# A graph attention kernel: slot sums by a tree of additions, list loads from ScalarE, unchecked tile numbers

## What was changed

Four edits, all in the attention rounds. The 9-way strided reduction over slots becomes three halving additions in place and one addition into the running sums, which are now shrunk in place instead of into a ninth row. The lists are loaded by ScalarE behind its exponentials, not by SyncE; the list is extended by the first round's chunks so that the next layer's first lists are loaded by the last round. VectorE loads the tile's number after the gathered rows have landed, without a bounds check and without the semaphore that told it that the list was there. The maxima and the destination terms lie beside the running sums in one tensor, and one Exp runs ahead of ScalarE's loop.

```diff
@@ GpSimd, chunk_gathers
                             take(pool, ell_landed[u // LISTED], 16)
-                            pool.sem_inc(tile_known, 1)
                         take(pool, rows_free)
@@ SyncE
-            rounds = sp.value_load(meta[0:1, 0:1], min_val=1, max_val=CHUNKS // RING)
-            for layer in range(3):
-                with sp.Fori(0, rounds) as it:
-                    for n in range(LISTS):
-                        take(sp, ell_free)
-                        sp.dma_start(ell_list[n][:, :], ell_d[:, bass.ds(it * RING + n * LISTED, LISTED), :].rearrange("p k c -> p (k c)"))\
-                          .then_inc(ell_landed[n], 16)
@@ ScalarE
+            def load_list(n, at):
+                act.dma_start(ell_list[n][:, :], ell_d[:, at + n * LISTED:at + (n + 1) * LISTED, :].rearrange("p k c -> p (k c)") if isinstance(at, int)
+                              else ell_d[:, bass.ds(at + n * LISTED, LISTED), :].rearrange("p k c -> p (k c)")).then_inc(ell_landed[n], 16)
...
+            act.dma_start(ell_d[:, bass.ds(rounds * RING, RING), :], ell_d[:, 0:RING, :]).then_inc(ell_wrapped, 16)
...
-                rounds = act.value_load(meta[0:1, 0:1], min_val=1, max_val=CHUNKS // RING)
+                s.activation(shrink[RING - 1], zero_t[:, 0:HEADS], ACT.Exp)
+                act.wait_ge(ell_wrapped, 16)
                 with act.Fori(0, rounds) as it:
...
+                        if u % LISTED == LISTED - 1:
+                            load_list(u // LISTED, (it + 1) * RING)
@@ VectorE
             def chunk_tile(u):
-                return dve.value_load(ell[u][0:1, TILE_AT:TILE_AT + 1], min_val=0, max_val=T - 1)
+                return nc.values_load(ell[u][0:1, TILE_AT:TILE_AT + 1], engines=(mybir.EngineType.DVE,), min_val=0, max_val=T - 1,
+                                      skip_runtime_bounds_check_because="list_tile writes the numbers of T tiles and no others")
...
-                    def weigh(u, tile):
+                    def weigh(u):
                         dve.wait_ge(rows_landed[u], (it + rounds * l + 1) * GROUP)
                         signal(ticks["dve"])
+                        tile = chunk_tile(u)
                         now = bass.ds(tile, 1)
...
-                        if u % LISTED == LISTED - 1:
-                            signal(ell_free)
+                        return tile
                     def fold(u, tile):
-                        at = sums[:, bass.ds(tile, 1), :].rearrange("p a (h q) -> p (a h) q", h=HEADS)
-                        v.tensor_tensor(kept[u], at, shrink[u].unsqueeze(2).to_broadcast([P, HEADS, c + 1]), ALU.mult)
+                        at = sums_h[:, bass.ds(tile, 1), :, :].rearrange("p a h q -> p (a h) q")
+                        dve.wait_ge(exp_done, u + 1)
+                        v.tensor_tensor(at, at, shrink[u].unsqueeze(2).to_broadcast([P, HEADS, c + 1]), ALU.mult)
                         msg = row_h[u][:, :, :, 0:c]
                         link(v.tensor_tensor(msg, msg, exp_ps[u][:, 0:SLOTS, :].unsqueeze(3).to_broadcast([P, SLOTS, HEADS, c]), ALU.mult))
-                        link(v.tensor_reduce(tile_of(sums, tile), by_slot[u], AX.X, ALU.add))
-                    tiles = [known_tile(0)]
+                        half = SLOTS // 2
+                        while half:
+                            low, high = rows[u][:, 0:half * width], rows[u][:, half * width:2 * half * width]
+                            link(v.tensor_tensor(low, low, high, ALU.add))
+                            half //= 2
+                        at = tile_of(sums, tile)
+                        link(v.tensor_tensor(at, at, rows[u][:, 0:width], ALU.add))
                     for u in range(RING):
-                        weigh(u, tiles[u])
-                        if u + 1 < RING:
-                            tiles.append(known_tile(u + 1))
-                        take(dve, exp_done)
-                        fold(u, tiles[u])
+                        fold(u, weigh(u))
                     link.reset()
+                    signal(exp_done, -RING)
```

More of the change, by code:

```diff
@@ L135, in program @@
     vec_d = dram("vec_d", (NP,))
-    ell_d = dram("ell_d", (P, CHUNKS, CHUNK), I32)
+    ell_d = dram("ell_d", (P, CHUNKS + RING, CHUNK), I32)
     adj_d = dram("adj_d", (PAIRS, P, T * WIDE))
@@ L175, in program @@
         y_t = sb("y_t", [P, 2, NP])
-        acc = sb("acc", [P, T * max(gat_row)])
+        acc = sb("acc", [P, T * (max(gat_row) + 2 * HEADS)])
         x_res = sb("x_res", [P, T, D])
         h_in = sb("h_in", [P, T, D])
-        sd = sb("sd", [P, T, HEADS])
-        m_all = sb("m_all", [P, T, HEADS])
         den = sb("den", [P, T, HEADS])
@@ L240, in program @@
         ell = [ell_list[u // LISTED][:, u % LISTED * CHUNK:(u % LISTED + 1) * CHUNK] for u in range(RING)]
-        rows_all = sb("rows_all", [P, RING * (SLOTS + 1) * max(gat_row)])
-        rows = [rows_all[:, u * (SLOTS + 1) * max(gat_row):(u + 1) * (SLOTS + 1) * max(gat_row)] for u in range(RING)]
+        rows_all = sb("rows_all", [P, RING * SLOTS * max(gat_row)])
+        rows = [rows_all[:, u * SLOTS * max(gat_row):(u + 1) * SLOTS * max(gat_row)] for u in range(RING)]
         zero_row, junk_a = rows_all[0:1, 0:NP + 1 + P], rows_all[:, 0:NP]
@@ L323, in program @@
         ell_landed = [sem(f"ell_landed{n}") for n in range(LISTS)]
-        ell_free = sem("ell_free")
+        ell_wrapped = sem("ell_wrapped")
         rows_free = sem("rows_free")
         rows_landed = [sem(f"rows_landed{u}") for u in range(RING)]
-        tile_known = sem("tile_known")
         res_made, res_copied = ([sem(f"{n}{u}") for u in range(2)] for n in ("res_made", "res_copied"))
@@ L474, in _ @@
             sp.dma_start(x1_d.rearrange("(p t) f -> p t f", p=P), x_res[:, :, :]).then_inc(x1_stored, 16)
-            take(sp, ell_done)
-            rounds = sp.value_load(meta[0:1, 0:1], min_val=1, max_val=CHUNKS // RING)
-            for layer in range(3):
-                with sp.Fori(0, rounds) as it:
-                    for n in range(LISTS):
-                        take(sp, ell_free)
-                        sp.dma_start(ell_list[n][:, :], ell_d[:, bass.ds(it * RING + n * LISTED, LISTED), :].rearrange("p k c -> p (k c)"))\
-                          .then_inc(ell_landed[n], 16)
         @block.gpsimd
@@ L756, in _ @@
                 s.activation(h_t[:, n:n + width], banks[0:D, i % 2, 0:width], ACT.Copy).then_inc(ht_copied, 1)
+            def load_list(n, at):
+                act.dma_start(ell_list[n][:, :], ell_d[:, at + n * LISTED:at + (n + 1) * LISTED, :].rearrange("p k c -> p (k c)") if isinstance(at, int)
+                              else ell_d[:, bass.ds(at + n * LISTED, LISTED), :].rearrange("p k c -> p (k c)")).then_inc(ell_landed[n], 16)
+            take(act, ell_done)
+            rounds = act.value_load(meta[0:1, 0:1], min_val=1, max_val=CHUNKS // RING)
+            for n in range(LISTS):
+                load_list(n, 0)
+            act.dma_start(ell_d[:, bass.ds(rounds * RING, RING), :], ell_d[:, 0:RING, :]).then_inc(ell_wrapped, 16)
             strip = 0
@@ L813, in _ @@
                     last.then_inc(silu_done, high - low)
+            for n in range(LISTS):
+                act.wait_ge(ell_landed[n], 16)
         @block.tensor
@@ L1501, in _ @@
                 wide, c, width = GAT_OUT[l], head[l], gat_row[l]
-                sums = acc[:, 0:T * width].rearrange("p (t w) -> p t w", w=width)
-                sums_h = acc[:, 0:T * width].rearrange("p (t h q) -> p t h q", h=HEADS, q=c + 1)
+                tiles = acc[:, 0:T * (width + 2 * HEADS)].rearrange("p (t w) -> p t w", w=width + 2 * HEADS)
+                sums, m_all, sd = tiles[:, :, 0:width], tiles[:, :, width:width + HEADS], tiles[:, :, width + HEADS:]
+                sums_h = sums.rearrange("p t (h q) -> p t h q", h=HEADS)
                 def stage(step, u):
@@ L1563, in _ @@
+                        at = tile_of(sums, tile)
+                        link(v.tensor_tensor(at, at, rows[u][:, 0:width], ALU.add))
+                    for u in range(RING):
+                        fold(u, weigh(u))
                     link.reset()
+                    signal(exp_done, -RING)
                 link(v.reciprocal(den[:, :, :], sums_h[:, :, :, c]))
                 def stage_means(step, u):
-                    link(v.tensor_tensor(x_st[u][:, 0:PAIR * wide].rearrange("p (t c) -> p t c", c=c),
-                                         tiles_of(sums, step).rearrange("p t (h q) -> p (t h) q", h=HEADS)[:, :, 0:c],
-                                         tiles_of(den, step).rearrange("p t h -> p (t h)").unsqueeze(2).to_broadcast([P, PAIR * HEADS, c]), ALU.mult))
+                    link(v.tensor_tensor(x_st[u][:, 0:PAIR * wide].rearrange("p (t h c) -> p t h c", t=PAIR, c=c),
+                                         tiles_of(sums, step).rearrange("p t (h q) -> p t h q", h=HEADS)[:, :, :, 0:c],
```

(1 more changed line is left out.)

## The program it belongs to

```python
def _gat(x, src, dst, W, a_src, a_dst, bias, n_nodes):
    H, C = a_src.shape
    xw = (x @ W).reshape(n_nodes, H, C)
    al_s = jnp.einsum('nhc,hc->nh', xw, a_src)
    al_d = jnp.einsum('nhc,hc->nh', xw, a_dst)
    logits = jax.nn.leaky_relu(al_s[src] + al_d[dst], LRELU_SLOPE)
    m = jax.lax.stop_gradient(jax.ops.segment_max(logits, dst, num_segments=n_nodes))
    e = jnp.exp(logits - m[dst])
    denom = jax.ops.segment_sum(e, dst, num_segments=n_nodes)
    alpha = e / denom[dst]
    out = jax.ops.segment_sum(alpha[:, :, None] * xw[src], dst, num_segments=n_nodes)
    return out.reshape(n_nodes, H * C) + bias
```

## Baseline

| what | value |
|---|---|
| time, median of 3 runs | 5434.33 us |
| the profiled execution: its time / its span | 5435.4 us / 5433.4 us |
| busy: VectorE (DVE) | 3179.6 us, 59% |
| busy: GpSimd (POOL) | 2918.7 us, 54% |
| busy: ScalarE (ACT) | 647.5 us, 12% |
| busy: TensorE (PE) | 806.2 us, 15% |
| weighing, means of its five operations, L1539 to L1543 | 188, 265, 225, 280, 237 ns |
| ScalarE's table loads at L784, 117 of them | 1283 ns each |
| weighting the gathered values, L1553, layers 0 and 1 | 2280 ns |

### Profiler output for the unedited kernel

How to read it: one execution, slowest core, us unless ns; L and a number is a source line. 1 busy time by engine, 2 the same in 40 slices (tenths; PEclk the granted TensorE clock), 3 DMA queues, 4 the chain that set the end, 5 groups by cost and what they waited for, 6 DMA issues and landing times. The chain is left out here.

```text
span 5433.4 us, 37845 instructions
## 1 busy us (share of the span) xinstructions
PE 806.2 (15%) x8458; PEld 600.9 (11%) x8458; DVE 3179.6 (59%) x4466; ACT 647.5 (12%) x1443; POOL 2918.7 (54%) x3086
## 2 busy tenths in 40 slices
PE   1666764220000000005000000000130000000002
PEld 0555543110000000003000000000120000000001
DVE  5888512447777777773677767777624344344443
ACT  2222400120000000003100000000020000000001
POOL 2000021366666666662666666666456666666663
PEclk9767877565555555557555555555565555555555
DMA  2222564044334443342443344334413222322231
GB/s 62 108 92 98 230 211 189 21 91 95 97 94 94 95 98 95 95 95 40 100 94 95 95 94 101 94 95 96 70 38 48 50 46 51 49 50 50 50 50 23
DMA packets 207385, 467.15 MB, mean 86 GB/s; under 512 B 120396, under 2 KB 122258, under 8 KB 202493
## 3 DMA queue, kind: packets, MB, share of 16 engines
q0 software_dynamic: 129072, 334.37, 27.8%
q1 hardware_dynamic: 65790, 128.60, 6.7%
q10 hardware_dynamic: 12384, 2.25, 0.3%
HBM read 408.30 MB, written 57.10 MB: 86 GB/s over the span
## 5 line engine op out<-in xcount | busy, mean ns | idle before, releaser
L492 POOL DMA_INDIRECT rows_all<-gat_tab,ell_list x2808 | 2654.5, 945 | 1326.2 <-issue 988.2
L1554 DVE TENSOR_REDUCE acc<-rows_all 128x2376 f32 (+1 forms) x351 | 1296.4, 3693 | 12.1
L1553 DVE TENSOR_TENSOR rows_all<-rows_all,banks 128x2048 f32<-128x2048 f32 (+1 forms) x351 | 675.7, 1925 | 0.0
L996 PE MATMUL banks<-ident,x_st 128*128 128x128 f32 x260 | 56.4, 302 | 4022.5 <-PEq L120 4022.5
L1551 DVE TENSOR_TENSOR rows_all<-acc,banks 128x264 f32<-128x264 f32 (+1 forms) x351 | 135.1, 385 | 813.5 <-issue 637.6
L996 PEld LDWEIGHTS banks<-ident,x_st 128*128 128x128 f32 x260 | 43.6, 210 | 4026.2 <-issue 4026.2
L1539 DVE COPY lrel<-m_all 128x8 f32 x351 | 65.8, 188 | 668.7 <-issue 427.6
L784 ACT ACTIVATE banks<-ex_in 128x72 f32<-128x72 f32 x351 | 82.1, 234 | 2256.1 <-issue 1737.3
L784 ACT ACT_TABLE_LOAD x117 | 150.1, 1283 | 1406.7 <-issue 1199.3
L492 POOL DMA_INDIRECT edges<-sw_d,edge_pick x28 | 32.3, 1155 | 412.0 <-POOLq L120 400.1
L854 PE MATMUL banks<-rows_all 128*128 128x52 bf16 x4992 | 189.7, 203 | 150.4 <-PEq L120 146.1
(11 more groups left out here) (267 smaller groups left out, 1926.5 us busy)
## 6 DMA issues: line engine op xcount, KB each, us to landing
rows_all<-gat_tab,ell_list POOLq DMA_INDIRECT x2808
x_t<-adj_d SPq DMA_DIRECT2D x11, 3328.0 KB
y_t<-adj_d SPq DMA_DIRECT2D x11, 3328.0 KB, 11.1
adj_d<-x_t SPq DMA_DIRECT2D x7, 3328.0 KB, 10.0
adj_d<-y_t SPq DMA_DIRECT2D x6, 3328.0 KB, 9.9
ell_list<-ell_d SPq DMA_DIRECT2D x351, 4.5 KB
acc<-key_d SPq DMA_DIRECT2D x1, 1664.0 KB, 6.3
acc<-vec_d SPq DMA_DIRECT2D x1, 1664.0 KB
```

Of the source, the lines that this page charges most:

```text
L492: return g.indirect_dma_start(out=dst, out_offset=None, in_=table, in_offset=bass.IndirectOffsetOnAxis(ap=idx, axis=0))
L996: t.matmul(to, x_st[u][:, (b * kout[l] + f) * P:(b * kout[l] + f + 1) * P], ident[:, :], start=True, stop=False)
L1553: link(v.tensor_tensor(msg, msg, exp_ps[u][:, 0:SLOTS, :].unsqueeze(3).to_broadcast([P, SLOTS, HEADS, c]), ALU.mult))
L1554: link(v.tensor_reduce(tile_of(sums, tile), by_slot[u], AX.X, ALU.add))
```

## Forecast, written ahead of the run

GpSimd's gathers race VectorE, whose late slot releases hold them above 30 us a round, a floor near 4965 us. At 31 us a round, 3.0 x 117 = 350 us, or 390 with the Exp table, gave 5040 us, range 4960 to 5190.

## On the chip

Run time went down by 1.1%.

The changed kernel takes 5377.28 us (median of 6 runs, 5364.31 to 5384.39). The kernel before, run beside it, takes 5433.25 us (6 runs, 5428.64 to 5444.64). The ratio is 0.9891, 95% interval 0.9875 to 0.9907: 56 us faster, where 393 were forecast (5433 to 5040). The profiled execution took 5383.64 us, its span is 5382.1 us.

A forecast was written before the change was run, and what follows sets the result against it.

The forecast's parts named there:

- 10.0 us a chunk and 30 us a round: GpSimd's gathers in the attention rounds: 945 ns plus 0.30 us of issue, 1.25 us each, the floor near 4965 us.
- the 470 us above it: GpSimd's loss in the attention rounds, 4 us a round, waiting for slots VectorE released late; the most to win.
- let layer 2 fall to 30: Layer 2's rounds, with half the columns, should fall to the gathers' 30 us; layers 0 and 1 to 30 to 32.
- 1.25 + 0.70 + 0.43 + 0.43 = 2.8 us: The tree's four VectorE additions in layers 0 and 1, replacing the 4.38 us reduction, saving 1.5 us a chunk.
- the waits that go with the checks and the handshake: VectorE's waits before shrinking and copying operations, 813.5 and 668.7 us together, much of it "issue", said to be removed.
- the table load: ScalarE's Exp table, loaded each round; no longer loading it would bring the gain from 350 to 390 us in all.
- The feared price of the tile number loaded after landing: VectorE's chunk: stalls belonging to the load stand bare, 8.4 + 3.4 us, 35.4 a round, about 5600 us; slower 0.04.

## Afterwards

### Why the forecast had the direction right and the size wrong

**What sets the time.** The attention rounds go at the pace that the indirect gathers keep up over time, 33.0 us for the 24 gathers of a round on average over a layer, and the kernel before was already within about 1.0 us of it. It is shown by the run that kept the other edits and left weighting and summing out altogether: VectorE had 6.7 us less to do in every chunk of layers 0 and 1 than with the 9-way reduction, waited 2726.0 us for landings, and the rounds still took 33.0 us (ratio to the kernel before 0.9799, 0.9782 to 0.9816). With half of the gathers left out too, a round took 17.3 us and the kernel 0.633 of its time, though GpSimd was then held up now and then as well. By the gathers' busy time and the idle time before them, a round took 34.0 us before ((2654.5 + 1326.2) / 117) and 33.7 after. The change could win about (34.0 - 33.0) x 117 = 117 us in the rounds; it won 39 of them.

The average hides two paces. From the first gather of a round to that of the next, on average over the three layers:

| kernel | first 9 rounds of a layer, us each | the 29 after them, us each |
|---|---|---|
| before | 33.9 | 34.1 |
| changed | 33.5 | 33.7 |
| changed, with the reduction put back | 31.3 | 33.6 |
| changed, with weighting and summing left out | 30.8 | 33.6 |

A layer can start at 30.0 us a round, but after nine rounds every kernel that makes all the gathers is at 33.6 us, 1.40 us a gather, or above. VectorE was busy 939 us of layer 0 with the reduction put back and 184 us with weighting and summing left out, so it isn't VectorE that sets the 33.6; six more ScalarE instructions in a chunk didn't change them either.

**The step that failed: "10.0 us a chunk and 30 us a round".** The forecast took 1.25 us for a gather, 945 ns and 0.30 us of issue, called 30 us a round the floor, and the 470 us above it GpSimd's waiting for slots released late. The 1.25 us were right for the first rounds of a layer. But they were not kept up: with weighting and summing left out, the later rounds still took 33.6 us, and the mean over a layer is 33.0 / 24 = 1.375 us a gather. That is 0.125 us x 2808 = 351 us of the 470 that even leaving out VectorE's weighting and summing didn't win. Layer 2 gave the hint before the change: VectorE was busy 42% of the time of its gathers (561 of 1323 us) and 70% in layer 0 (936 of 1328 us), and yet the layer's gathers took 1323 us, against 1328 and 1322 in the others. The forecast didn't weigh that, and let layer 2 fall to 30.

**The second step that failed: the tree priced on VectorE only.** 1.25 + 0.70 + 0.43 + 0.43 = 2.8 us was right (2.83 measured), but the tree is a net loss here. With the 9-way reduction put back and all else of the change kept, the kernel took 5337.16 us, 0.9775 of the kernel before it; the whole change reaches only 0.9891. With the tree alone the kernel took 1.0023 of its time (1.0012 to 1.0033). Time saved on VectorE is worth nothing beyond GpSimd's pace, and the tree charges GpSimd: the mean gather went from 945 to 993 ns, and single ones to 1.63 us, beside additions that read both operands from SBUF. With one operand of each halving addition in PSUM they took 945 ns again.

The Trainium skill ("SBUF — State Buffer", section "Who interferes with whom") says that a VectorE instruction with two SBUF inputs contends with a GpSimd instruction that reads SBUF. The trace agrees, by these 945 and 993 ns.

But the stretch is not the whole loss. The kernel with the operand in PSUM, which has more instructions in a chunk, took 5458.85 us against 5458.81: what the gathers got back, GpSimd lost in waiting. The tree also has four dependent additions in place of one reduction, and in stretches each dependent VectorE instruction starts 0.7 to 2.1 us late, so that GpSimd stands 5.70 us for a buffer. How the 1.2% divide between stretched gathers and more dependent steps stays open: the run that took the stretch away changed the number of instructions as well. When they are lost can be told: of the 67 us that the rounds of the changed kernel take longer than those with the reduction put back, 61 fall in the first nine rounds of the layers, where GpSimd could still go at 30 us a round. After them the tree costs next to nothing, 33.7 against 33.6 us a round, as both are at the gathers' pace.

**What was right.** The direction, and one of the two sources of gain that the forecast named, the waits that go with the checks and the handshake; the tree, which it named first, loses, so the direction is owed to the other edits alone. The edits other than the tree (list loads on ScalarE, no checks, no handshake, the table load gone) win 2.25% and bring the rounds to 33.1 us, nearly all that can be had beside 33.0. With them the idle time before the gathers that ended with GpSimd's sequencer fell from 253.9 to 15.6 us; with the tree on top it is 133.4. Which of those edits does it was not taken apart. The table load did leave ScalarE's loop. The feared price of the tile number loaded after landing, a round of 35.4 us and 5600 us in all, didn't come: these edits end faster with that load in place.

**The range, 4960 to 5190.** The pace of the gathers forbade it: without any weighting and summing the kernel takes 5323.89 us, beside 5435.95 for the kernel before. A range that allowed for the pace's being unknown would have reached from there up.

### What to carry to other kernels

Before a saving is forecast on one side of a race, the floor of the other side should be taken from a long stretch in which that side isn't held up, not from its best spacing or its first rounds; here 1.25 us between two gathers became 1.40 after nine rounds and 1.375 over a layer, and over two thirds of the hoped-for gain were never there (117 of 393 us could be had). If a stage with half the work takes as long as the full one, as layer 2 did, the work is not what sets its time. And a cheaper operation on VectorE that reads two operands from SBUF has a second price, on the gathers of GpSimd beside it, which the line of the gathers shows (945 to 993 ns) and the line of the operation doesn't.

### What the runs showed of the hardware

- With VectorE's weighting and summing left out, the indirect gathers ran at two paces: 1.25 us from start to start, 30.0 us for 24, in most of the first eight rounds of a layer, and 1.40 us on average, 33.6 us for 24, from the tenth on. Single spacings were then 1.25, 1.40 and some of 1.54 to 2.1 us. With the 9-way reduction, and VectorE busy five times as long, it was 33.6 us too. It was the same with rows of 264 and of 136 floats (0.42 and 0.27 of the DMA engines' time in layers 0 and 2), so the bytes don't set it. What does, was not tried.
- In the changed kernel the 960 gathers beside the tree's additions, which read both operands from SBUF, took 1.08 us on average, the other 1848 took 0.95. With one operand of the halving additions in PSUM all took 945 ns. Gathers can last longer for another reason too: with weighting and summing left out they took 1040 ns.
- In stretches of the changed kernel, and of the one with an operand in PSUM, VectorE's instructions started late on inputs of its own, often 0.67 to 1.18 us each and sometimes over 2 us, and consecutive ones some 1.40 us apart, as far as the gathers of the second pace are (a link between the two was not tried); elsewhere the same instructions of the weighing follow one another within 0.3 us or so. In the stretch shown, GpSimd had been gathering without a pause. Six more ScalarE instructions a chunk didn't make it dearer (0.9805 against 0.9775, intervals overlapping; 33.1 us a round in both), so it is no limit that counts the instructions of all engines alike. Its cause stays open.
